# Output stored by indexed transfers from GpSimd, and the last expert stage's second weights addressed by a register

**Trace summary.** How to read it: one execution, slowest core, us unless ns; L and a number is a source line. 1 busy time by engine, 2 the same in 40 slices (tenths; PEclk the granted TensorE clock), 3 DMA queues, 4 the chain that set the end, 5 groups by cost and what they waited for, 6 DMA issues and landing times.

```text
span 2349.8 us, 41887 instructions
## 1 busy us (share of the span) xinstructions
PE 2001.6 (85%) x15732; PEld 1261.5 (54%) x15732; DVE 1443.8 (61%) x3752; ACT 888.5 (38%) x1506; POOL 205.8 (9%) x215
## 2 busy tenths in 40 slices
PE   2799995787876687899998739999999999989996
PEld 1467762554554355567776434444444444337775
DVE  5843346666566455523333738999999999943332
ACT  1344342443432233354432554444444444223331
POOL 0310001101001000000001330000101000000000
PEclk9899996888898677899999855555555555579998
DMA  6000003222000222300000452112122221200000
GB/s 254 0 1 0 0 6 72 51 50 59 2 0 25 58 55 59 69 1 1 0 0 19 127 119 45 42 42 46 41 45 44 43 45 43 88 19 1 0 0 18
DMA packets 172382, 93.31 MB, mean 40 GB/s; under 512 B 89312, under 2 KB 166032, under 8 KB 171408
## 3 DMA queue, kind: packets, MB, share of 16 engines
q1 hardware_dynamic: 171432, 91.08, 15.7%
q10 hardware_dynamic: 816, 0.39, 0.1%
HBM read 68.09 MB, written 22.96 MB: 39 GB/s over the span
## 4 chain that ended last, share of the span: by engine, by line
PE 44%; issue 33%; DVE 15%; DMA 3%; POOL 2%; SPq 2%; ACT 1%; POOLq 0%; DVEq 0%; ACTq 0%
PE bank L811 10%; PE bank L794 10%; PE bank L1176 6%; PE bank L1146 5%; DVE arena L1456 4%; PE bank L1162 4%; DVE arena L1449 3%; DVE arena L491 1%; DMA arena<-arena 1%; PE bank L467 1%; PE bank L1096 1%; PE bank L1190 1%; POOL rstd L261 1%; PE bank L523 1%; DVE y L279 1%
## 5 line engine op out<-in xcount | busy, mean ns | idle before, releaser
L811 PEld LDWEIGHTS bank<-arena 128*128 128x128 f32 x3520 | 420.9, 197 | 58.0 <-issue 41.0
L811 PE MATMUL bank<-arena 128*128 128x128 f32 x3520 | 426.4, 281 | 16.3 <-DVE y L979 14.6
L794 PE MATMUL bank<-normed_t,arena 128*128 128x512 f32 x896 | 411.5, 608 | 9.0 <-ACT arena L868 4.6
L1282 ACT ACTIVATE arena<-bank 128x512 f32<-128x512 f32 x512 | 275.4, 596 | 371.4 <-PE bank L1146 371.0
L976 DVE SCALAR_TENSOR_TENSOR y<-bank,gates,y 128x128 f32<-128x128 f32 x480 | 135.2, 344 | 353.3 <-PE bank L811 351.5
L1449 DVE TENSOR_TENSOR arena<-arena 128x512 f32<-128x512 f32 x512 | 328.5, 683 | 37.2 <-ACT arena L1282 27.3
L1456 DVE TENSOR_TENSOR arena<-bank,arena 128x512 f32<-128x512 f32 x512 | 328.5, 683 | 17.6 <-PE bank L1162 15.3
L1146 PEld LDWEIGHTS bank<-arena 18*128 18x128 bf16 x4096 | 200.6, 115 | 227.3 <-ACT arena L1282 150.1
L1146 PE MATMUL bank<-arena 18*128 18x64 bf16 x4096 | 264.8, 281 | 41.5 <-DMA arena<-dtp_scr 40.6
L1176 PE MATMUL bank<-arena 128*32 128x256 f32 x2048 | 276.8, 634 | 0.8 <-DVE arena L1456 0.8
L794 PEld LDWEIGHTS bank<-normed_t,arena 128*128 128x128 f32 x896 | 167.8, 195 | 191.3 <-issue 177.7
(11 more groups left out here) (266 smaller groups left out, 1960.2 us busy)
## 6 DMA issues: line engine op xcount, KB each, us to landing
arena<-q_scr SPq DMA_DIRECT2D x48, 192.0 KB
arena<-k_scr SPq DMA_DIRECT2D x48, 192.0 KB
arena<-dtp_scr SPq DMA_DIRECT2D x192, 48.0 KB
arena<-up_scr SPq DMA_DIRECT2D x128, 72.0 KB
arena<-bp_scr SPq DMA_DIRECT2D x128, 36.0 KB
arena<-in_f_up SPq DMA_DIRECT2D x2, 2048.0 KB
arena<-in_f_down SPq DMA_DIRECT2D x2, 2048.0 KB
q_scr<-arena SPq DMA_DIRECT2D x8, 384.0 KB, 2.6
```

Source lines behind the costliest of these rows:

```text
L794: pe.matmul(bank[:, u % 4, :], up[:, u * P:(u + 1) * P], normed_t[:, :], start=True, stop=True)\
L811: m = pe.matmul(bank[:, 4 + i % 2, t_ * D:(t_ + 1) * D], hidden(k, i, f, slice(t_ * P, (t_ + 1) * P)), down[:, (h0 + f) * D:(h0 + f + 1) * ...
L1282: act.activation(to, bank[:, fill_bank(f), :].rearrange("p (d x u) -> p x d u", d=8, u=2), ACT.Exp).then_inc(ss["decay"], 1)
```

**Timings so far.**

| what | value |
|---|---|
| median of 3 runs | 2354.49 us (2354.16 to 2360.81) |
| the profiled execution, its own time | 2351.62 us |
| span of its profile | 2349.8 us |
| TensorE busy (share of the span) | 2001.6 us (85%) |
| VectorE busy | 1443.8 us (61%) |
| GpSimd busy | 205.8 us (9%) |
| f3 begins, last group's last add begins | about 2081 us, 2336.76 us |

**Computes.**

```python
def _moe(x, Wr, br, W1, b1, W2, b2):      # x 2048 x 128, 8 experts, 512 hidden
    logits = xt @ Wr + br
    top_vals, top_idx = jax.lax.top_k(logits, 2)
    ...
    gate = jax.nn.softmax(sparse_logits, axis=-1)
    h = jax.nn.relu(jnp.einsum('td,edh->teh', xt, W1) + b1)
    y = jnp.einsum('teh,ehd->ted', h, W2) + b2
    out = jnp.einsum('ted,te->td', y, gate)
```

**Modification.** The output is written by sixteen indirect transfers issued by GpSimd, with row numbers from a new input `out_at`; SyncE's stores go, and both engines wait for the landing. In f3, TensorE loads a number from a new input `expert_at` (expert times 512) into a register ahead of each expert's second matmuls, and their weights are addressed by it.

```diff
+            ("expert_at", [1, E], I32), ("out_at", [P, NCH], I32),
...
                 h0 = hid_tiles(k, i)
+                if k == "f3":
+                    at_ = pe.value_load(w["expert_at"][0:1, i:i + 1], min_val=0, max_val=(E - 1) * 512)
...
                 for t_ in range(TILES):
                     for f in range(n_tiles):
+                        weights = down[:, bass.ds(at_ + f * D, D)] if k == "f3" else down[:, (h0 + f) * D:(h0 + f + 1) * D]
                         m = pe.matmul(bank[:, 4 + i % 2, t_ * D:(t_ + 1) * D], hidden(k, i, f, slice(t_ * P, (t_ + 1) * P)),
-                                      down[:, (h0 + f) * D:(h0 + f + 1) * D], start=f == 0, stop=f == n_tiles - 1)
+                                      weights, start=f == 0, stop=f == n_tiles - 1)
...
-        out_rows = out.rearrange("(s c t) d -> c s t d", s=NSEQ, c=NCH)
-            "const": ["ident", "rank8", "causal2", "part_masks"],
+            "const": ["ident", "rank8", "causal2", "part_masks", "expert_at", "out_at"],
...
-            sp.wait_ge(steps["f3"], GROUPS * STEPS["f3"])
-            for c in range(NCH):
-                sp.dma_start(out_rows[c], stream[:, c, :]).then_inc(stored, 16)
             sp.wait_ge(stored, 16 * NCH)
...
+            need(pool, "const")
+            pool.wait_ge(steps["f3"], GROUPS * STEPS["f3"])
+            for c in range(NCH):
+                pool.indirect_dma_start(out, bass.IndirectOffsetOnAxis(w["out_at"][:, c:c + 1], 0), stream[:, c, :], None,
+                                        bounds_check=NSEQ * SEQ - 1).then_inc(stored, 16)
+            pool.wait_ge(stored, 16 * NCH)
...
+    t["expert_at"] = (np.arange(E) * 512)[None].astype(np.int32)
+    t["out_at"] = (pos[:, None] // CH * SEQ + np.arange(NCH)[None] * CH + pos[:, None] % CH).astype(np.int32)
```

More of the change, by code:

```diff
@@ L11 @@
 BF16 = mybir.dt.bfloat16
+I32 = mybir.dt.int32
 AX_X = mybir.AxisListType.X
```

**Estimate beforehand.** The prediction took TensorE to set the pace in the last stage (f3), with the store exposed at the end. It summed 2354.5 + 29 (loads) + 20 (addresses) + 10 (store) = 2413 us, range 2368 to 2475 us.

**After the run.**

| what | before | after |
|---|---|---|
| median of 3 runs | 2354.49 us | 2369.85 us (2366.40 to 2370.24) |
| the profiled execution, its own time | 2351.62 us | 2366.40 us |
| span of its profile | 2349.8 us | 2364.6 us |
| TensorE / VectorE busy | 2001.6 / 1443.8 us | 1997.4 / 1442.7 us |
| GpSimd busy | 205.8 us | 222.1 us |

A forecast was written before the change was run, and what follows sets the result against it.

The forecast's parts named there:

- register terms: In f3 on TensorE's sequencer: register loads, 29 us, and address arithmetic, 20 us, both added to the kernel's time.
- 32 x 0.9 = 29 us: In f3: 32 register loads on TensorE, each estimated as two VectorE turns between linked operations, 0.9 us, all charged.
- The address term: In f3: two or three register operations for each of 512 calls, 40 ns a call beyond the spare time, 20 us.
- The store term: At the end: GpSimd builds 128 row descriptors for each of 16 transfers, 1.3 us each against SyncE's 0.65, +10 us.
- The way to the other side: f3 and store: register work runs ahead under queued matmuls, GpSimd issues like SyncE, 2357 us; within 0.3% had chance 0.06.

**Why the prediction was wrong: the register terms were hidden, the store's was not.**

The kernel became slower by 15.4 us (2369.85 against 2354.49 us, ratio 1.0057, interval 1.0035 to 1.0080), and the main cause is the store: it accounts for 12.3 of the 14.8 us between the two profiles. Sixteen indexed transfers from GpSimd follow each other every 1.28 us where SyncE's plain ones take 0.65 us, with nothing beside them, and lengthen the end of the program from 13.0 to 25.3 us. With the stores alone changed the kernel took 2368.01 us, 1.0059 times before. With the register-addressed weights alone changed it took 2360.28 us, 1.0011 (0.9985 to 1.0038).

- The direction was right, and the measured 2369.85 us lies just above the lower bound of 2368 us. The size was not: 59 us were forecast in sum (2413 us), nearly four times what was measured, and 49 of them were put on the register work, which turned out to cost nothing that shows. That the time came near the lower bound is no merit of the sum.
- The step that failed: "32 x 0.9 = 29 us" for the loads of a number from SBUF into a register of TensorE, one for each expert and group of the last stage (f3). It took each load as dead time of the array, since the waits behind it cannot be looked at before the value is back. That is so for the sequencer, but the array does not stand still then: it works off the pairs of weight load and matmul already queued, be they of an expert's first or second matrix product. Measured from a load's start to the first matmul that uses it, that is 1.9 us at experts 6 and 7, 2.1 us at expert 0, 4.1 us at experts 1, 2 and 4, where four first matmuls are among the queued ones, and 1.0 us at experts 3 and 5, where the sequencer has waited for other engines just before. The first second matmul needs the load, its check and one address operation, which are done 0.8 to 0.9 us after the load's start, so even 1.0 us is enough, and a group of f3 (512 tokens through all eight experts) takes 60.0 us at full clock with the loads as without. The prediction saw cover only where first matmuls are queued, for five of eight experts; queued second matmuls cover a load just as well, and yet all 32 loads were charged in full.
- Four loads of the same number for each expert in place of one, with plain stores from SyncE, showed the limit: 2385.94 us, 5.7 us more for each group. The first address is then there only after 2.7 to 2.8 us, and the five experts with a lead below that wait, while those with 4.1 us do not.
- The address term, "40 ns a call beyond it, 20 us", failed in size and count. It assumed two or three register operations at each of 512 calls. The trace has 128 of 46 ns, four for an expert, since the four token tiles use the same four addresses. With loads and addresses together the group still takes 60.0 us, so they cost nothing either.
- The store term, +10 us from 1.3 us a transfer, was the right size and a little small: 1.28 us a transfer measured, 10.1 us for the sixteen, and 12.3 us in all, because the first begins 1.05 us after the add and not 0.03 us, and the end of the program comes 3.1 us after the last in place of 1.9 us. That the guess of 1.3 us came so near is in part luck, as its reason, 128 row descriptors to be built by GpSimd, did not hold: plain transfers of the same rows issued by GpSimd take 0.61 us each, and that kernel took 2357.80 us (ratio 1.0010, 0.9991 to 1.0029); indexed ones of 64 rows are still 1.21 us apart. The price is for each indexed transfer, and hardly for each row.
- The way to the other side that the prediction named, loads and arithmetic running ahead under queued matmuls and GpSimd issuing as fast as SyncE, came true in its first half, and in its second for plain transfers, not for indexed ones.
- What neither changes: the last group of f3 was 1.6 us longer in the profiled execution of the changed kernel. TensorE was granted 0.50 of its clock for 3.4 us there and not before. The last group was long as well with the indexed stores and no registers, with plain stores from GpSimd and no registers, and with four loads an expert and SyncE's stores; it was not with one load an expert and SyncE's stores; and in the kernel before the two groups ahead of it were long. So it goes with neither part of the change. What decides which groups have it is not known.

Open: executions of one and the same kernel spread by up to 22 us (2342 to 2365 us for the registers alone). In the profiled ones f3 began between 2081 and 2095 us, with the same code ahead of it; why is not known. So a cost of the register work below about 9 us is excluded by the trace of the stage, not by the median, and the 3 us between the store's 12.3 us and the 15.4 us of the medians are within the spread. What makes an indexed transfer dear inside GpSimd is open too.

**What to carry to other kernels.**

Price what TensorE's sequencer does against its lead over the array, not against zero: read when a register load starts and when the matmuls that use it start. While the lead (here 1.9 to 4.1 us, 1.0 us behind a wait for another engine) covers the load and its first address (here 0.8 to 0.9 us) it is free; past that the array waits for what is missing, and each further load adds its full spacing, 0.65 us. At the end of a program there is nothing to hide behind, so each transfer's issue time counts in full: keep the stores in plain patterns (from GpSimd in place of SyncE they cost 1.1 us here), and if rows must be named by an index, count the transfers before the rows (tried with 64 and 128 rows).

**What the runs showed of the hardware.**

- A load of one number from SBUF into a register of TensorE took 0.30 us, and loads behind one another came every 0.65 us with their bound checks. The Trainium skill ("DMA: Bandwidth & Descriptors", Latency and other measured facts) puts the floor of such a load at about 600 ns; the recorded duration here is half that, the spacing with the check in it is near it.
- GpSimd's plain transfers of 128 rows of 512 bytes leave every 0.61 us on average, SyncE's every 0.65 us. GpSimd's indexed ones of 128 rows leave every 1.28 us and those of 64 rows every 1.21 us.
- A stretch at half clock of 3.4 us came in some groups of one stage and not in others, and in other groups from one profiled kernel to the next, though TensorE did the same work ahead of it (0.84 us idle, then small matmuls); it costs 1.6 us each time: groups of the same work are 60.0 or 61.6 us long. A difference of one or two of these between two traces says nothing of a change.
